# A mixture-of-experts stage: shared experts straight from turned node tiles, routed units added to the output by scatters

### What is the reference?

```python
xn = _layernorm(x, axis=-1)                                  # x: 1250 x 768
x = x + gnn(xn, edge_index, W, b) + mix(xn, ...)             # graph convolution, linear attention
x = x + ffn(_layernorm(x, axis=-1), ...)

def ffn(x, ...):                                             # T = 1250, H = 768, I = 384
    scores = jax.nn.softmax(x @ gate_w.T, axis=-1)           # E = 8 routed experts
    _, topk_idx = jax.lax.top_k(scores, 2)
    topk_w = jnp.take_along_axis(scores, topk_idx, axis=-1)
    topk_w = topk_w / (topk_w.sum(axis=-1, keepdims=True) + 1e-08)
    combine = jnp.zeros((T, E)).at[jnp.arange(T)[:, None], topk_idx].add(topk_w)
    routed_out = jnp.einsum('teh,te->th', _swiglu_all(x, *routed), combine)
    shared_out = _swiglu_all(x, *shared).sum(axis=1) / 2     # NS = 2 shared experts
    return shared_out + routed_out

def _swiglu_all(x, gw, uw, dw):                              # every expert on every token
    h = jax.nn.silu(jnp.einsum('th,eih->tei', x, gw)) * jnp.einsum('th,eih->tei', x, uw)
    return jnp.einsum('tei,ehi->teh', h, dw)
```

### What does the change do?

The turned rows of the mix, already on chip for the logits, are split there and kept (`att_hi`, `att_lo`). The shared experts come as ten units of 250 nodes, two node tiles each, that read these parts directly, with no gather and no turning; each shared expert's weights are loaded and split once for its five units, and its result is added to `x1` from the banks. `x1` is stored to the output as soon as the second shared expert has added to it, and its room then serves as buffers. The 17 routed units work as before, but their scaled rows are added to the output in memory by indirect DMAs with an addition, one after the other; empty slots point at 128 spare rows behind the output. The combination is gone. The router's gate weights come already laid out for the chip, and the logits wait for them where they are first used; the first expert's weights are loaded during the mix.

```diff
             queries(nc, m)
             next_phase()
+            m["raw_u"] = keep("raw_u", [P, KB * HC], F32, mid)
+            m["raw_d"] = keep("raw_d", [P, KB * HC], F32, mid)
             mix(nc, m)
             next_phase()
-        experts(nc, m)
-        next_phase()
-        combine(nc, m)
+            experts(nc, m)
 
...
-            sp.dma_start(gate[:], a["gate_t"].rearrange("(k p) e -> p k e", p=P)).then_inc(gate_loaded, 16)
...
+            sp.dma_start(gate[:].rearrange("p k e -> p (k e)"), a["gate_t"]).then_inc(gate_loaded, 16)
+            sp.dma_start(m["raw_d"][:], a["experts"][2, NE]).then_inc(m["d_loaded"], 16)
             sp.wait_ge(lo_r, 1)
...
+            sp.wait_ge(lo_r, 2)
+            sp.dma_start(m["raw_u"][:], a["experts"][1, NE]).then_inc(m["u_loaded"], 16)
...
+                    act.wait_ge(xt_r, t + 1)
+                    act.activation(m["att_hi"][:, :, t * TP:(t + 1) * TP], xn_t[t % 2][:], ACT.Copy
+                                   ).then_inc(xt_hi_r, 1)
...
+            def xt_low(t):
+                dve.wait_ge(xt_hi_r, t + 1)
+                at = (slice(None), slice(None), slice(t * TP, (t + 1) * TP))
+                dve.tensor_tensor(m["att_lo"][at], xn_t[t % 2][:], f32(m["att_hi"][at]), ALU.subtract
+                                  ).then_inc(xt_lo_r, 1)
+
...
+        raw = {"g": m["staging"], "u": m["raw_u"], "d": m["raw_d"]}
+        w_hi = {w: m["room"][:, n * KB * HC:(n + 1) * KB * HC] for n, w in enumerate("gud")}
+        w_lo = {w: keep(f"lo_{w}", [P, KB * HC], F32R, ctx) for w in "gud"}
+        x_hi, x_lo = [m[n][:, :, 0:UT] for n in ("att_hi", "att_lo")]
+        x_in = [m["x1_room"][:, n * UB * C:(n + 1) * UB * C].rearrange("p (u c) -> p u c", u=UB) for n in range(2)]
+        y_f = [m["x1_room"][:, (2 * UB + n) * C:(2 * UB + n + 1) * C] for n in range(2 * UB)]
...
+        def shared(n):
+            return isinstance(n, int) and n < SHARED
+
+        def weights_of(n):
+
+            return n // SU if shared(n) else n - SHARED + NS
+
+        def new_weights(n):
+
+            return not shared(n) or n % SU == 0
+
+        def unit_tokens(n):
+            return ST if shared(n) else UT
...
+            def load(at, e, ws):
                 for w in ws:
-                    sp.wait_ge(lo_r[w], n + 1)
+                    sp.wait_ge(lo_r[w], at)
                     sp.dma_start(raw[w][:], a["experts"]["gud".index(w), bass.ds(e, 1), :, :].rearrange(
                         "a p c -> (a p) c")).then_inc(loaded[w], 16)
 
-            sp.wait_ge(routing.consts, 3 * NS)
-            load(0, "u")
-            with sp.Fori(0, NS * SU - 1) as n:
-                load(n + 1, "gu")
-                load(n, "d")
+            def load_routed(at, ws):
+                sp.reg_load(which, m["unit_expert"][0:1, bass.ds(at - NS, 1)])
+                load(at, sp.snap(which, min_val=0, max_val=NE - 1), ws)
+
+            def store_rows(c):
+                sp.wait_ge(y_r, 2 + ND * (SU + c + 1))
+                sp.dma_start(m["out"][c * ST:(c + 1) * ST, :].rearrange("(i p) c -> p i c", p=TP),
+                             x1[:, 2 * c:2 * c + 2, :]).then_inc(x1_stored[c], 16)
+
+            for at in range(1, NS):
+                load(at, NE + at, "gud")
             sp.wait_ge(routing.rows_r, 1)
-            with sp.Fori(NS * SU - 1, NU - 1) as n:
-                load(n + 1, "gu")
-                load(n, "d")
-            load(NU - 1, "d")
+            load_routed(NS, "gud")
+            for c in range(SU - 1):
+                store_rows(c)
+            load_routed(NS + 1, "gu")
+            store_rows(SU - 1)
+            load_routed(NS + 1, "d")
+            with sp.Fori(NS + 2, NL) as at:
+                load_routed(at, "gud")
...
+                if not isinstance(r, int) or r >= 2:
+                    wait_alone(pool, x_turned, IB * (r - 1), m["passed"])
+                else:
+                    wait_alone(pool, x1_stored[at], 16, m["passed"])
...
+            def allow(r):
+
+                pool.wait_ge(y_added, 16 * UB * (r - 1))
                 pool.sem_inc(y_free, 1)
...
+            def aim(r, at):
+                pool.tensor_copy(targets[at][:], m["slot_table"][:, bass.ds(r * UB, UB), 0].bitcast(I32)
+                                 ).then_inc(aimed, 1)
+                wait_alone(pool, aimed, r + 1, m["passed"])
+
+            def add_rows(r, at, u):
+                if u:
+                    wait_alone(pool, y_added, 16 * (UB * r + u), m["passed"])
+                wait_alone(pool, y_r, 2 + ND * (SHARED + r) + 2 * u + 2, m["passed"])
+                pool.indirect_dma_start(m["out"], bass.IndirectOffsetOnAxis(ap=targets[at][:, u:u + 1], axis=0),
+                                        y_f[UB * at + u][:], None, compute_op=ALU.add).then_inc(y_added, 16)
+
+            def step(r, at):
+
+                if not isinstance(r, int) or r + 2 < NR:
+                    gather(r + 2, at)
+                if not isinstance(r, int) or r >= 2:
+                    allow(r)
+                behind = not isinstance(r, int) or r >= 1
+                if behind:
+                    aim(r - 1, 1 - at)
+                    add_rows(r - 1, 1 - at, 0)
+                low_down(r + NS)
+                if behind:
+                    add_rows(r - 1, 1 - at, 1)
...
+            low_down(0)
             routing.constants(pool)
+            routing.send(pool, range(TJ))
+            low_down(1)
+            routing.fetch(pool)
             gather(0, 0)
             gather(1, 1)
...
+            for c in (2, 3):
+                pool.wait_ge(x1_stored[c], 16)
+                pool.sem_inc(y_free, 1)
+            step(0, 0)
+            pool.wait_ge(x1_stored[4], 16)
+            step(1, 1)
+            with pool.Fori(1, (NR - 3) // 2) as t:
                 step(2 * t, 0)
                 step(2 * t + 1, 1)
...
+            for r in range(NR - 3, NR):
+                step(r, r % 2)
+            pool.wait_ge(y_added, 16 * UB * (NR - 1))
+            aim(NR - 1, (NR - 1) % 2)
+            for u in range(UB):
+                add_rows(NR - 1, (NR - 1) % 2, u)
+            pool.wait_ge(y_added, 16 * UB * NR)
...
                 pe.wait_ge(read, 2 * n + 1)
+                nt = unit_tokens(n)
+                if shared(n):
+                    hi, lo = [m[part][:, :, n % SU * ST:(n % SU + 1) * ST] for part in ("att_hi", "att_lo")]
+                else:
+                    hi, lo = x_hi, x_lo
                 for i in range(IB):
...
-            def pair_of_units(t, summed=False):
+            def turn_and_down(r, at, turns, n):
+                turn(r, at, turns, [0, 1])
+                down(n, [0])
+                turn(r, at, turns, [2])
+                down(n, range(1, ND))
+
+            for n in range(SHARED):
+                gate_up(n)
+                if n == RANK_AT:
+                    routing.group_sums(pe)
+                if n == SHARED - 1:
+                    pe.wait_ge(routing.sums_read, 1)
+                    turn_and_down(0, 0, 1, n - 1)
+                elif n:
+                    down(n - 1)
+            gate_up(SHARED)
+            turn_and_down(1, 1, 1, SHARED - 1)
+            with pe.Fori(0, (NR - 3) // 2) as t:
                 for v in range(2):
...
-                    down(n - 1, range(1, ND))
...
+                    gate_up(r + SHARED)
+                    turn_and_down(r + 1, v, t + 2, r + SHARED - 1)
             gate_up(NU - 2)
...
+            def add_shared(n):
+
+                for q in range(ND):
                     u, h = q // 2, q % 2
-                    if q == 0:
-                        dve.wait_ge(y_free, n + 1)
                     dve.wait_ge(d_done, 1 + ND * n + q + 1)
-                    dve.tensor_scalar(y_f[u][:, h * HC:(h + 1) * HC], DB[q % 2][:, 0:HC],
-                                      m["slot_table"][:, bass.ds(n * UB + u, 1), 1], None, ALU.mult
+                    at = x1[:, 2 * (n % SU) + u, h * HC:(h + 1) * HC]
+                    dve.scalar_tensor_tensor(at, DB[q % 2][0:TP, 0:HC], 1.0 / NS, at, ALU.mult, ALU.add
+                                             ).then_inc(y_r, 1)
+
+            def y_rows(n, at):
+
+                r = n - SHARED
+                dve.wait_ge(y_free, r + 1)
+                for q in range(ND):
+                    u, h = q // 2, q % 2
+                    dve.wait_ge(d_done, 1 + ND * n + q + 1)
+                    dve.tensor_scalar(y_f[UB * at + u][:, h * HC:(h + 1) * HC], DB[q % 2][:, 0:HC],
+                                      m["slot_table"][:, bass.ds(r * UB + u, 1), 1], None, ALU.mult
                                       ).then_inc(y_r, 1)
...
+            def body(n, at=None):
+                if new_weights(n + 1):
+                    low("g", weights_of(n + 1))
                 hidden(n)
-                x_low(n + 1)
-                if behind:
-                    y_rows(n - 1, range(ND))
-                low("u", n + 1)
+                if not shared(n + 1):
```

(264 more changed lines are left out.)

76 lines of the change are left out of this document (36 added, 40 removed).

### What does the profiler show before the change?

The page is one execution under the profiler, slowest core; times in us unless marked ns, Lnnn a source line. Parts: engine busy times, 40 slices in busy tenths (PEclk is TensorE's granted clock), DMA queues, the critical chain, the costliest instruction groups (busy, mean ns, idle before and its releaser), DMA issues. The chain is left out here.

```text
span 1803.9 us, 26515 instructions
## 1 busy us (share of the span) xinstructions
PE 1417.8 (79%) x8954; PEld 1325.0 (73%) x8954; DVE 957.6 (53%) x1571; ACT 716.9 (40%) x1347; POOL 650.3 (36%) x489
## 2 busy tenths in 40 slices
PE   4799958886388769988872987997879999999920
PEld 4799957775366559977662977887778999998910
DVE  7650017773499832255552543765335688885413
ACT  1211216662398621066552123543434454455300
POOL 2157756563500022011201003344744455554343
PEclk9899977886699989978885997998889999999965
DMA  5343331224100020013243125565545788886335
GB/s 164 135 171 86 86 94 29 55 65 176 34 1 1 16 87 1 7 53 92 79 103 96 47 68 217 184 222 197 207 161 212 261 276 265 283 286 244 133 95 196
DMA packets 69759, 233.72 MB, mean 130 GB/s; under 512 B 32846, under 2 KB 39684, under 8 KB 57411
## 3 DMA queue, kind: packets, MB, share of 16 engines
q1 hardware_dynamic: 46732, 159.23, 26.9%
q0 software_dynamic: 21664, 69.80, 11.6%
q10 hardware_dynamic: 1300, 3.84, 0.5%
HBM read 179.98 MB, written 52.64 MB: 129 GB/s over the span
## 5 line engine op out<-in xcount | busy, mean ns | idle before, releaser
L102 PE MATMUL bank<-unit_hi,room 128*128 128x256 f32 x972 | 274.5, 282 | 3.0 <-DVE unit_lo L2139 3.0
L103 PE MATMUL bank<-unit_lo,room 128*128 128x256 f32 x972 | 274.0, 282 | 0.0
L104 PE MATMUL bank<-unit_hi,room 128*128 128x256 f32 x972 | 274.0, 282 | 0.0
L1943 POOL TENSOR_TENSOR room<-raw_d,room 128x2304 fp32r<-128x2304 f32 x27 | 158.5, 5870 | 288.0 <-ACT room L2084 288.0
L116 POOL DMA_INDIRECT edges<-set_pair,set_row x160 | 200.5, 1253 | 57.5 <-issue 45.5
L104 PEld LDWEIGHTS bank<-unit_hi,room 128*128 128x128 f32 x972 | 187.6, 193 | 0.0
L102 PEld LDWEIGHTS bank<-unit_hi,room 128*128 128x128 f32 x972 | 184.8, 190 | 3.6 <-issue 1.8
L103 PEld LDWEIGHTS bank<-unit_lo,room 128*128 128x128 f32 x972 | 184.8, 190 | 0.0
L102 PE MATMUL bank<-room,unit_h_hi 128*128 128x384 f32 x324 | 122.5, 378 | 53.2 <-DVE y_f L2165 45.1
L2165 DVE TENSOR_SCALAR y_f<-bank,slot_table 128x384 f32<-128x384 f32 x108 | 64.4, 615 | 123.9 <-PE bank L104 77.6
L103 PE MATMUL bank<-room,unit_h_hi 128*128 128x384 f32 x324 | 115.3, 356 | 0.0
(11 more groups left out here) (320 smaller groups left out, 3873.0 us busy)
## 6 DMA issues: line engine op xcount, KB each, us to landing
staging<-in_experts SPq DMA_DIRECT2D x27, 1152.0 KB, 9.1
raw_u<-in_experts SPq DMA_DIRECT2D x27, 1152.0 KB, 5.0
raw_d<-in_experts SPq DMA_DIRECT2D x27, 1152.0 KB, 6.8
y<-y_f POOLq DMA_DIRECT2D x54, 384.0 KB, 6.8
xn<-room SPq DMA_DIRECT2D x2, 3750.0 KB, 14.9
qk<-stage SPq DMA_DIRECT2D x4, 1875.0 KB
room<-xn POOLq DMA_DIRECT2D x2, 3750.0 KB, 17.5
shared_rows<-y POOLq DMA_DIRECT2D x20, 375.0 KB, 9.9
```

Of the source, the lines that this page charges most:

```text
L102: pe.matmul(out, a_hi, b_hi, start=(k == 0), stop=False)
L103: pe.matmul(out, a_hi, b_lo, start=False, stop=False)
L104: return pe.matmul(out, a_lo, b_hi, start=False, stop=(k == n - 1))
L1943: pool.tensor_tensor(w_lo["d"][:], raw["d"][:], f32(w_hi["d"][:]), ALU.subtract).then_inc(lo_r["d"], 1)
```

### What were the times without the change?

| What | Value |
|---|---|
| Median of 3 runs | 1801.36 us (1801.24 to 1802.83) |
| The profiled execution | 1805.49 us, span 1803.9 us |
| TensorE busy | 1417.8 us (79%) |
| VectorE busy | 957.6 us (53%) |
| ScalarE busy | 716.9 us (40%) |
| GpSimd busy | 650.3 us (36%) |
| First and last scaling of a unit's result | 1132.0 and 1730.8 us |

### What was expected?

The prediction took TensorE's matmuls to bound the expert stage; 1801 less 50 (tail), 65 (shared units and waits), 18 (gate load) and 8 (start), plus 6 (splitting) gave 1666 us; it predicted 1668 us, range 1632 to 1742.

### Did it help?

Run time went up by 3.3%.

The changed kernel takes 1860.55 us (median of 4 runs, 1860.07 to 1864.71) against 1802.09 us for the kernel before on the same chip: a ratio of 1.033, 95% interval 1.0314 to 1.0347. It is slower by 58 us. The profiled execution has a span of 1863.1 us, 59.2 us more than before.

A forecast was written before the change was run, and what follows sets the result against it.

The forecast's parts named there:

- the first one: Expert stage: TensorE sets the pace at about 21 us a unit; VectorE, ScalarE and the weight loads fit under that.
- The strongest way to be wrong: Routed units: an adding scatter takes 14 us or more, GpSimd needs some 31 us a unit, end near 1830 us.
- The tail: After the last unit: two scatters, about 22 us with issue, replace the 74 us gather tail, saving some 50 us.
- Shared units: Ten shared units without turning and with 6 of 256 columns fewer: 18 us instead of 21, saving 30 us.
- The routing's hole: From 1280 to 1330 us: 13 idle microseconds and a clock of 0.81 stay, perhaps deeper under shorter units.
- the 45.8 us of waits: Shared units: VectorE held by the store order for reading rows back, mostly passed on to TensorE; about 35 us saved.
- The gate load: Mix: the gate load held it 27.1 us; the weight split must still be waited for, so 18 us saved.
- Start of the experts: First unit, 1070 to 1100 us: weights loaded and no gather save about 8 of 15 idle microseconds.
- splitting in the mix: Mix: splitting the turned rows adds a few microseconds, counted as 6 us in the sum.
- vanished waits: Shared units: waits from reading rows back disappear, about 35 us saved beside the units' 30 us.

### Why was the prediction wrong?

The main cause: the kernel was forecast to fall to 1668 us and rose to 1860.55 us, because the change also put SyncE's weight loads in another order. Gate, up and down weights of one routed unit are now issued together. The down load waits for GpSimd's split of the previous down weights, so the gate load behind it, whose buffer is free, waits too. A routed unit then takes 34 us instead of 21. With only the old order put back into the changed kernel it took 1669.38 us, 191 us less; with only the new order put into the kernel before, that went from 1800.61 to 2097.13 us. The 191 us agree with the trace: 15 gate loads are issued in the loop, and 15 times 12.9 us are 193 us.

The step that failed is the first one, that the weight loads fit under 21 us of matmuls. Their transfers do: three loads of 5 to 13 us overlap. Their issue does not, since it hangs on a wait in SyncE's order that the diff rewrote: in the changed kernel SyncE waits 486.5 us for GpSimd's split, 30 us of each 34. The prediction took the share of busy time for the answer and did not follow who allows a load. SyncE's own waits in the kernel before, which it did not use, show that loads go out only when allowed: from 1320 to 1735 us it waited 252.3 us for VectorE's low parts and 105.2 us for GpSimd's split.

The strongest way to be wrong was named as adding scatters of 14 us or more, with an end near 1830 us. The time is not far off, but that is not what happened: a scatter landed in 5.8 us (median), and with the additions replaced by plain stores the changed kernel still took 1852.14 us.

A point on the scatters. Each waits for the one before it. The Trainium skill, page "DMA: Bandwidth & Descriptors", section "Rules for kernel authors", says that an accumulating DMA reads its destination and writes it later, and that one must wait for the earlier DMA's semaphore before another touches the same bytes; no run here tried it without. What the addition and the order cost together was measured: with the old load order, plain stores that do not wait for each other saved 7.9 us, 6 of them in the tail.

The other terms, each against the trace:

- The tail. Forecast: the combination goes, two scatters take about 22 us, 50 us saved. Measured from the start of the last matmul to the end: 73.4 us before, 16.2 us after. Right in kind, and better by 7 us: the first of the last two scatters left at 1845.59 us, before the last matmul started (1846.94 us), so only the second, at 1851.72 us, stands wholly behind the matmuls.
- Shared units. Forecast 18 us each. Measured 18.9 us between the hidden rows' high parts of two units (1119.46 to 1138.38 us), at full clock. Ten of them against 21.2 us a unit before give 23 us, not the 30 that were counted.
- The routing's hole. Forecast to stay. It is gone: from 1150 to 1200 us, while slots are placed and sent, TensorE is busy 50 of 50 us. Before, 1280 to 1330 us held 13 idle microseconds, and the waits of that stretch say why:

```profile
PE bank L102 <- DVE y_f L2165: 16.3, 2, 9.7
DVE y_f L2165 <- POOLq L1949: 15.3, 2, 9.2
```

TensorE waited for VectorE to scale a unit's rows, and VectorE for GpSimd to allow it, which stood behind the sending and fetching of slots in GpSimd's order. That is part of the 45.8 us of waits that the forecast put down to reading rows back and struck off: 22.4 of them fall before 1330 us, and the first rows are read back at 1402 us. So the forecast kept the hole in one term and removed its cause in another. The new shared units scale nothing for a store and wait for no such permission.

- The gate load. Forecast 18 us saved of a wait of 27.1 us. Measured: the wait is 26.2 us. The gate load was the last thing to arrive, but the weight split arrived with it: in the kernel before, the low part of the first weights was ready at 984.6 us and TensorE started at 985.1 us. What the mix waits for is the end of the attention before it, whose last rows came from memory only at 973.96 us. The change could take half a microsecond there, no more, and did: from the work on those rows to the mix's first matmul it is 11.1 us before and 10.7 us after (978.09 to 988.74).
- Start of the experts and splitting in the mix. Forecast 8 us saved and 6 us lost. From the mix's first matmul to the first copy of down weights the changed kernel needs 113 us (988.7 to 1101.8), the kernel before 128.7 us (985.1 to 1113.8): some 15 us saved in all, where the forecast's two terms left 2; what the splitting cost within it is not told apart.

With the load order put back the kernel took 1669.38 us, 1.4 us above the forecast. That does not make the sum right term by term: the gate term was 17 us too good, and the tail (7 us) and the start of the experts (14 us) too poor by about as much together. That the sum came out is luck in these terms. From the first copy of down weights to the last matmul that kernel needs 552.0 us (1099.2 to 1651.2), the kernel before 616.7 us (1113.8 to 1730.5): 65 us saved, which is what shared units and vanished waits had been given together, though not each (23 us rather than 30 for the units).

### What carries over to other kernels?

In a queue that issues in order, as SyncE's did here, a load that may go out stands behind one that may not: write down for every issue what it waits for, and put those whose buffers come free early ahead of those that come free late. When a diff regroups loads, follow one turn of the loop from the load to the instruction that frees its buffer and back; busy shares say nothing of it. And a wait ends with what arrives last: before counting it as saved, look for what arrives next to last, and whether another term of the sum already holds it.

### What did the runs show of the hardware?

A scatter with addition of 128 rows of 3 KB to memory landed in 5.8 us (median) in the changed kernel, and in 7.0 us with the old load order, where the DMA engines are busier (a share of 0.79 from 1450 to 1500 us, against 0.47). With the additions out, a plain store of the same bytes landed in 2.7 us, and in 2.8 us with the old load order as well (shares of 0.32 and 0.65 in that stretch). In the kernel before it took 6.8 us; why is not shown, but a busier set of DMA engines alone is not enough. The Trainium skill, page "DMA: Bandwidth & Descriptors", section "Anatomy of one DMA — SWDGE (gpsimd) path", fits such a transfer as 2.0 us plus bytes over 436e3; for 384 KB that is an estimate of 2.9 us. The 2.7 and 2.8 us agree; the 5.8 us of this scatter with addition are twice that, so the fit does not hold for it, nor for the plain store of the kernel before.

The granted clock was lower where TensorE had gaps. With matmuls for 68 of 100 us it was 0.80 on average from 1500 to 1600 us, so part of that time was at the lower of its two levels, 1.2 GHz instead of 2.4: after a gap of 10.8 us the matmuls of 384 columns at 1529 us start 0.32 us apart, where those at full clock start 0.17 to 0.18 us apart. With the load order put back the granted clock was 1.00. Over three routed units, from one down load to the third after it, TensorE was busy 70.0 of 102.0 us in the changed kernel (1510.91 to 1612.95) and 62.4 of 63.5 us with the order put back (1476.64 to 1540.18). So of the 12.8 us that each of these units lost, 10.3 us were idle and 2.5 us were matmuls that ran longer: the waits cost more than their own length.
